# Four compacted lists instead of five ahead of the tail of a sparse matrix series

## What was changed

One constant is changed. The tail's code is written in terms of it and is the same before and after.

```diff
-LISTS = 5
+LISTS = 4
 TAIL = TERMS - LISTS
 BLOCKS = -(-TAIL // STEP)
 LIST_U = {k: 4 if k < 3 else 2 if k < 5 else 1 for k in range(2, LISTS + 2)}
```

## The computation

```python
def A_apply(v):
    return scale * segment_sum(edge_w[:, None] * v[edge_dst], edge_src, num_segments=n)
def substep(v, _):                       # N_SUB = 4 times
    def taylor(carry, k):                # k = 1 .. M_TERMS = 20
        term, acc = carry
        term = A_apply(term) / k
        return ((term, acc + term), None)
```

## The kernel as it stood

| what | value |
|---|---|
| median of 3 runs | 4426.77 us (4425.11 to 4432.02) |
| profiled execution, its own time | 4422.68 us |
| its span | 4421.0 us |
| busy share, POOL (GpSimd) | 74% |
| busy share, DVE (VectorE) | 67% |
| busy share, PE (TensorE) | 62% |
| busy share, ACT (ScalarE) | 22% |
| mean granted TensorE clock | 0.616 of full speed |

### Its profile

The page is one execution under the profiler, slowest core; times in us unless marked ns, Lnnn a source line. Parts: engine busy times, 40 slices in busy tenths (PEclk is TensorE's granted clock), DMA queues, the critical chain, the costliest instruction groups (busy, mean ns, idle before and its releaser), DMA issues. The chain is left out here.

```text
span 4421.0 us, 50150 instructions
## 1 busy us (share of the span) xinstructions
PE 2752.4 (62%) x9651; PEld 1813.4 (41%) x9651; DVE 2948.0 (67%) x6748; ACT 987.6 (22%) x2638; POOL 3252.0 (74%) x2545
## 2 busy tenths in 40 slices
PE   5744888888886667674688887331277730355554
PEld 3322555555554445453455555331144420122222
DVE  8983788778787999996799998221267630344443
ACT  0001222222222333332344443000011100122221
POOL 5777888888885777773788886777356668778887
PEclk9975888788886555555555555555555555555555
DMA  8211222222223555555444443111134422111111
GB/s 218 51 35 40 62 60 59 62 59 59 62 64 101 134 134 134 133 134 87 104 113 115 115 114 96 15 16 14 9 107 114 115 63 18 36 41 41 41 41 33
DMA packets 549661, 336.85 MB, mean 76 GB/s; under 512 B 374171, under 2 KB 490924, under 8 KB 549367
## 3 DMA queue, kind: packets, MB, share of 16 engines
q1 hardware_dynamic: 301735, 230.68, 18.6%
q0 software_dynamic: 141504, 63.14, 10.6%
q10 hardware_dynamic: 106382, 42.64, 4.1%
HBM read 188.78 MB, written 152.51 MB: 77 GB/s over the span
## 5 line engine op out<-in xcount | busy, mean ns | idle before, releaser
L727 POOL DMA_INDIRECT out_rows<-l_o,l_ixe x400 | 485.5, 1214 | 229.2 <-issue 229.2
L831 PE MATMUL banks<-place,sort_hiT 125*125 125x400 f32 x800 | 426.1, 667 | 33.4 <-DVE sort_hiT L783 29.9
L2320 PE MATMUL banks<-ident,l_h 125*64 125x125 f32 x400 | 92.4, 412 | 452.5 <-DVE l_h L231 452.5
L706 PEld LDWEIGHTS banks<-w_sb,n_z 128*125 128x125 f32 x1600 | 315.9, 305 | 137.9 <-issue 124.9
L720 POOL DMA_INDIRECT c_g<-qs_dst_by_edge,c_ixj x200 | 273.4, 1367 | 115.4 <-issue 107.5
L714 POOL DMA_INDIRECT t_g<-h_by_edge,t_ix x200 | 251.9, 1259 | 125.3 <-ACT t_ix L1491 75.3
L706 PE MATMUL banks<-w_sb,n_z 128*125 128x64 f32 x1600 | 333.9, 395 | 0.0
L370 POOL DMA_INDIRECT xq<-in_x,src_i x200 | 251.1, 1255 | 99.2 <-issue 99.2
L1121 POOL DMA_INDIRECT sorted_edges<-rec,c_ixp x200 | 261.4, 1307 | 67.5 <-issue 60.4
L714 POOL DMA_INDIRECT c_words<-node_words,c_ixd x200 | 265.3, 1327 | 61.0 <-issue 61.0
L714 POOL DMA_INDIRECT c_x<-in_x,c_ixd x200 | 260.4, 1302 | 66.1 <-issue 61.7
(11 more groups left out here) (394 smaller groups left out, 7335.9 us busy)
## 6 DMA issues: line engine op xcount, KB each, us to landing
n_x<-in_x SPq DMA_DIRECT2D x100, 224.0 KB
n_xb<-in_x SPq DMA_DIRECT2D x100, 224.0 KB
out_rows<-n_o SPq DMA_DIRECT2D x100, 224.0 KB
terms<-zeros ACTq DMA_DIRECT2D x3, 5943.4 KB
sort_src<-in_src_pad SPq DMA_DIRECT2D x50, 244.1 KB
sort_hi<-hi_by_edge SPq DMA_DIRECT2D x50, 244.1 KB
out_rows<-l_o,l_ixe POOLq DMA_INDIRECT x400, 2.8
terms<-t_tr SPq DMA_DIRECT2D x50, 127.0 KB
```

The costliest lines, as they stand in the source:

```text
L706: ins = pe.matmul(bank[7][0:P, (h * U + u) * C:(h * U + u + 1) * C], self.Z[h][:, tile_at(u)], w4_sb[:, :], start=False, stop=h * U + u == ...
L727: pool.indirect_dma_start(out=table, out_offset=bass.IndirectOffsetOnAxis(ap=ix[:, u:u + 1], axis=0), in_=rows_sb[:, u * f:(u + 1) * f], i ...
L831: ins = pe.matmul(self.sel[0:P, a, 0:HALF], lane(self.hiT[b][:, :], i), place[:, a * HALF:(a + 1) * HALF], start=True, stop=True)
L2320: ins = pe.transpose(lane(bank[4 * a + i][0:C, 0:CE], u), rU(H[a])[:, i * U + u, :], ident[0:P, 0:P])
```

## On the chip

About level: a run takes 0.33% less time than it did.

The changed kernel takes 4413.75 us (median of 7 runs, 4406.41 to 4417.49) against 4426.77 us for the kernel before (7 runs, 4421.22 to 4432.02). The ratio is 0.9967 with a 95% interval of 0.9956 to 0.9979: faster, by about half of what was forecast. The profiled execution took 4414.10 us, with a span of 4412.4 us.

What follows compares the result with a forecast made beforehand. The prediction took the stretch around the change as a serial string of blocks, all on the path that sets the end. It summed 4426.77 - 27.61 + 0.14 = 4399.3 us, between 4393 and 4405.

Steps and rivals of the forecast that it cites:

- The serial string of blocks: Around the change, blocks never overlap: each first record load waits for the last block's scatters and the meeting of all engines.
- 27.61 us removed: Whole period of the fifth power, from its first load at 3141.83 us to the tail's at 3169.44, leaves the path.
- One operation more in the tail: The tail gains one operation, adding 0.14 us, since 45 of them took 6.26 us.
- The condition that the fifth list fits in 125 edges: List five was put at 84 edges give or take 15; the forecast holds only if it has at most 125.
- the slow loop over all edges: Fallback if list five exceeds 125 edges: 79 terms of 200 gathers, about 19,400 us more; chance of slower 0.03.
- The sum: Whole kernel: 4426.77 us before, less 27.61 for the fifth power, plus 0.14 in the tail, giving 4399.3 us.

## Looking back

### Why the prediction was right in its place and wrong in its sum

- **The serial string of blocks, and 27.61 us removed: right.** The prediction took the period of the fifth power's block, from its first load to that of the tail (the block that adds all terms left over), as wholly on the path. The stretch of the lists took 408.0 us before and 380.8 after, 27.2 us less. With one unused tile added to the changed kernel, so that all tiles stood at their old addresses, it took 4398.8 us against 4425.88, 27.1 us less, beside the forecast of 4399.3.
- **One operation more in the tail: right, and too small to matter.** The tail took 33.6 us before and 33.4 after.
- **The condition that the fifth list fits in 125 edges: right.** The tail ran, and the slow loop over all edges that would have cost some 19,400 us did not. The length was estimated from the random graph, and no row gives it exactly.
- **The sum: wrong, by a term that it did not have.** It took the fifth power's block out, put one operation in and left every other stage at its length. The constant also sizes a list of counter tiles. One tile fewer moved 495 on-chip tiles by 32 bytes, and the last layer, 600 us later and with the same code, grew from 631.1 to 641.1 us. These 32 bytes are the main cause of the 13.0 us measured where 27.5 were forecast: undoing them alone took the changed kernel from 4413.75 to 4398.8 us.

That cause is shown from both sides. With one unused tile back, the changed kernel ran at 0.9936 of the kernel before; with one unused tile more, the kernel before ran at 1.0031 of itself, 4439.6 us. With the unused tile placed so that only the last layer's tiles returned, that layer took 630.1 us.

How 32 bytes cost 10 us: in the last layer GpSimd issues gathers of rows and scatters of results one after the other, 0.3 us apart, and VectorE sums the gathered rows, prepares a mask and subtracts the mean in between. At the shifted places the gathered rows are used 1.85 us after the last gather's instruction instead of 1.78, so VectorE's sum and mask operation start that much later against the scatters that GpSimd is issuing. A mask operation that starts up to 0.57 us into a scatter takes 0.40 us; later than 0.58 it takes about 0.8, the subtraction then runs into the third scatter of the turn, and that scatter takes 1.60 us instead of 1.19. GpSimd's instructions fill the layer, so each such scatter lengthens it: 39 of 50 mask operations were long instead of 10, and the scatter group grew by 10.1 us. With the mask operation on ScalarE the layer took 625.4 us at the shifted places and 625.3 at the old ones, so the collision carries the layer's whole loss.

The Trainium skill, in "SBUF — State Buffer", section "Who interferes with whom", says that VectorE and GpSimd share a pair of ports, which `tensor_scalar` can take in its two-port modes, and that a VectorE operation with two inputs in SBUF contends with GpSimd's reads. The pattern agrees: the mask operation is a `tensor_scalar`, and the subtraction, with its inputs in SBUF, still runs for 0.53 us when the slow third scatter starts, in one turn of the kernel after (3994.07 + 0.67 - 3994.21). In a turn of the kernel before with a short mask operation it ended 0.05 us before that scatter began (4020.99 + 0.68 against 4021.72), and the scatter took 1.19 us. Which of the two operations holds the scatter was not tried by itself.

What stays open, first: why the gathered rows are used 0.07 us later. The packets that took longer in the last layer are the scatters' (177 ns in the mean against 147 with the tiles put back), and the gathers' took 191 and 190 ns. Second: which start address is enough, 64 or 256 bytes; with the tiles 64 bytes up the scatters' packets took 165 ns and the layer 632.7 us, between the two. Third: the stages ahead of the lists were 8.3 us longer in the profile after. The stretch from 385 us to the second convolution took 987.0 us before and 992.4 after, but 995.3 in the changed kernel with its tiles put back, so this does not follow the places. Over the profiles of all eight kernels it took between 987.0 us, at a granted TensorE clock of 0.83 of full speed, and 999.9, at 0.80; the two kernels with five lists have the shortest. One profile of each does not tell whether that is chance or the change, and it is not part of the explanation.

### What to carry to other kernels

A constant that sizes any on-chip tile moves every tile allocated behind it, so after such a change compare addresses as well as instructions, and pad to keep them. Before a saving is booked at full value, look in the later stages for two engines that miss each other by less than 0.1 us; here 0.07 us turned 29 of 50 mask operations long. A stage limited by GpSimd's indirect DMAs loses whatever VectorE's work adds to them: 10.1 us on the scatters was 10.0 us on this layer. When a gain comes out at half, compare the lengths of the stages one by one; the untouched stage that changed is the lead.

### What the runs showed of the hardware that was not expected

- A shift by 32 bytes of all tiles behind the counter tiles, with not one instruction changed, was worth 13.7 to 15.0 us of 4400 in both directions (4413.75 to 4398.8 us, and 4425.88 to 4439.59 us).
- The shift slowed the packets of the scatters, which read on-chip memory, from 147 to 177 ns in the mean, and left those of the gathers at 190 and 191 ns.
- An indirect DMA's instruction on GpSimd does not hold VectorE's mask operation up for all of its time: a start 0.54 us into it ran in 0.40 us, a start 0.67 us in took 0.79. The border was at 0.57 to 0.58 us in nearly all turns of six profiles.
